# Attention tail of a four-layer network: values taken from the scores' product, concepts of both chunks turned at once, and last scores in two row groups

**Profile.** How to read it: one execution, slowest core, us unless ns; L and a number is a source line. 1 busy time by engine, 2 the same in 40 slices (tenths; PEclk the granted TensorE clock), 3 DMA queues, 4 the chain that set the end, 5 groups by cost and what they waited for, 6 DMA issues and landing times.

```text
span 123.0 us, 1993 instructions
## 1 busy us (share of the span) xinstructions
PE 116.0 (94%) x709; PEld 99.6 (81%) x709; DVE 77.2 (63%) x242; ACT 51.6 (42%) x146; POOL 16.6 (14%) x27
## 2 busy tenths in 40 slices
PE   6999989999999999899979999999999999999991
PEld 6978868778689799899968886888999977676880
DVE  1679384688997886699533334493446765934641
ACT  4231959973422622101321010126764554658730
POOL 5009991000000000000000000024000030620000
PEclk9999999999999999999999999999999999999599
DMA  3999920000000000000000000000000000000022
GB/s 101 262 379 430 433 90 5 0 0 3 0 0 0 3 5 0 0 0 0 5 0 0 0 0 3 5 0 0 0 0 0 5 0 0 0 0 0 0 89 87
DMA packets 3033, 5.86 MB, mean 48 GB/s; under 512 B 464, under 2 KB 2640, under 8 KB 2896
## 3 DMA queue, kind: packets, MB, share of 16 engines
q1 hardware_dynamic: 2880, 5.73, 13.1%
q10 hardware_dynamic: 144, 0.01, 0.1%
HBM read 5.21 MB, written 0.52 MB: 47 GB/s over the span
## 4 chain that ended last, share of the span: by engine, by line
PE 80%; DVE 8%; ACT 7%; issue 2%; DVEq 0%; ACTq 0%
PE bank L949 13%; PE bank L967 8%; PE bank L1033 6%; PE bank L1026 4%; PE bank L1357 4%; PE bank L1230 3%; PE bank L1346 3%; PE bank L1284 3%; PE bank L1304 3%; PE bank L1296 3%; PE bank L1074 2%; PE bank L1339 2%; PE bank L1336 2%; PE bank L1314 2%; PE bank L1327 2%
## 5 line engine op out<-in xcount | busy, mean ns | idle before, releaser
L321 POOL TENSOR_TENSOR att_s<-xc,x 128x256 f32<-128x256 f32 x3 | 2.2, 725 | 64.9 <-DVE xc L849 64.9
L862 DVE TENSOR_REDUCE nmax<-bank 128x2 f32<-128x512 f32 x8 | 5.5, 692 | 5.7 <-PE bank L1284 3.1
L1026 PE MATMUL bank<-par,prob 128*128 128x128 f32 x48 | 8.0, 291 | 0.2 <-DVE prob L649 0.2
L1033 PE MATMUL bank<-spin 128*128 128x256 f32 x40 | 6.9, 342 | 1.2 <-DVE spin L533 1.2
L1026 PEld LDWEIGHTS bank<-par,prob 128*128 128x128 f32 x48 | 6.0, 152 | 2.0 <-issue 1.1
L1033 PEld LDWEIGHTS bank<-spin 128*128 128x128 f32 x40 | 6.4, 246 | 1.2 <-DVE spin L533 1.2
L327 POOL TENSOR_SCALAR att_c<-x,gbv 128x256 f32<-128x256 f32 x4 | 3.8, 953 | 20.5 <-DVE x L900 20.5
L949 PE MATMUL bank<-mixed_x,w_mix_cam 128*128 128x256 f32 x24 | 6.4, 384 | 0.0
L484 ACT COPY pt_sb<-bank 128x512 f32<-128x512 f32 x8 | 4.7, 586 | 4.1 <-PE bank L1026 4.1
L967 PE MATMUL bank<-mixed_s,w_mix_out_s 128*128 128x128 f32 x48 | 6.2, 275 | 0.0
L949 PE MATMUL bank<-mixed_x,w_raw_cam 128*128 128x256 f32 x24 | 6.2, 379 | 0.0
(11 more groups left out here) (238 smaller groups left out, 282.7 us busy)
## 6 DMA issues: line engine op xcount, KB each, us to landing
par<-in_late SPq DMA_DIRECT2D x1, 2029.5 KB, 9.4
wide_x<-in_x SPq DMA_DIRECT2D x2, 288.0 KB, 4.0
w_raw_sam<-in_w_sam SPq DMA_DIRECT2D x3, 192.0 KB, 4.0
w_raw_cam<-in_w_cam SPq DMA_DIRECT2D x3, 192.0 KB, 5.1
w_raw_out_s<-in_w_out SPq DMA_DIRECT2D x3, 192.0 KB, 5.2
w_raw_out_c<-in_w_out SPq DMA_DIRECT2D x3, 192.0 KB, 5.1
out<-y SPq DMA_DIRECT2D x4, 128.0 KB, 1.7
par<-in_early SPq DMA_DIRECT2D x1, 176.0 KB, 5.0
```

Source lines behind the costliest of these rows:

```text
L862: nc.vector.tensor_reduce(nmax[:, b, :], o[:, :].rearrange("p (i s) -> p i s", i=NCH), AX.X, ALU.max, negate=True).then_inc(ev["n_max"], 1)
L1026: m = nc.tensor.transpose(o[:, HW * j + P * i:HW * j + P * (i + 1)], prob[:, b, i, P * j:P * (j + 1)], ident)
L1033: mm(bank[k][:, 0:HW], spin[:, 0:P], spin[:, :], start=True, stop=True, skip_group_check=True)
```

**Timings so far.**

| | us |
|---|---|
| median of 3 runs | 129.65 (124.16, 129.65, 133.32) |
| the profiled execution | 124.77 |
| its span, first to last instruction | 123.0 |
| mean granted clock of TensorE | 0.986 of 2.4 GHz |

**Reference program.**

```python
# third layer, L = 16, 64 concepts
th, ph, g = conv1x1(x, w_theta), conv1x1(x, w_phi), conv1x1(x, w_g)     # 16 x 256 each
lat = softmax(th.T @ ph) @ g.T                                          # over 256 pixels
sa  = gamma_sa * conv1x1(lat, w_o) + x
enc = conv1x1(sa, w_theta)
lat2 = softmax(enc.T @ concepts.T) @ concepts                           # over 64 concepts
x3  = gamma_moca * conv1x1(lat2, w_o) + sa
# fourth layer, d = 16
q, k, v = conv1x1(x3, Wq) + bq, conv1x1(x3, Wk) + bk, conv1x1(x3, Wv) + bv
out = gamma * (v @ softmax(q.T @ k).T) + x3
```

**Patch.**

- The weights `w_g` are copied (by GpSimd, once) in front of the keys of each image, and the two score matmuls take 272 columns instead of 256. Their first 16 columns are the values of the chunk's pixels. `turn_values` goes; `copy_values` takes the columns out of PSUM, and it waits for the maximum too. The scores now lie in two banks, and the transposes behind them; since values come by even and odd pixels, the transposes take every second column.
- The exponents of both chunks' concepts lie side by side, 128 columns. One transpose turns them, and one matmul with a table of blocks (`con`, two blocks of 64 x 17, zeros beside them) gives both chunks' 34 columns.
- In the fourth layer queries and keys come twice from one projection, in four groups of 32 partitions (`w_qk3` widened to 128 columns, each 16 and 16 zeros). The scores of chunk 0 use rows 0 to 15, those of chunk 1 rows 32 to 47, and write different banks. The values are projected ahead of queries and keys, and the scores wait for the copied values too.
- The lists of steps of all three engines are new.

```diff
-        bank = [ctx.enter_context(nc.psum_tensor(f"bank{i}", [P, 512], F32)) for i in range(8)]
+        psum = ctx.enter_context(nc.psum_tensor("psum", [P, 8, 512], F32))
+        bank = [psum[:, i, :] for i in range(8)]
+        flat = psum[:, :, :].rearrange("p k s -> p (k s)")
...
+        def last_scores(b, i):
+            return flat[:, 2 * 512 * b + HW * (i + 1):2 * 512 * b + HW * (i + 2)]
...
+            pool.wait_ge(d_late, 16)
+            nc.gpsimd.tensor_copy(keys[:, :, 0:L], p1("w_g").unsqueeze(1).broadcast_to([P, B, L])).then_inc(ev["w_g_keys"], 1)
...
+            def copy_values(b):
+                act.wait_ge(ev["n_score"], b + 1)
+                act.wait_ge(ev["n_max"], b + 1)
+                nc.scalar.copy(gt[:, b, :, 0:L], psum[:, 2 * b:2 * b + 2, 0:L]).then_inc(ev["a_g_sb"], 1)
...
+                nc.scalar.copy(pt_sb[:, b, :, :].rearrange("p j (i s) -> p i j s", i=NCH),
+                               psum[:, 2 * b:2 * b + 2, HW:2 * HW].rearrange("p i (j s) -> p i j s", j=NCH)).then_inc(
+                                   ev["n_pt_sb"], 1)
...
-                nc.scalar.copy(pt2[:, b, :], bank[2 * b][0:NCON, 0:HW]).then_inc(ev["e_pt_sb"], 1)
+                nc.scalar.copy(pt2[:, b, :], bank[2 * b][:, 0:P]).then_inc(ev["e_pt_sb"], 1)
...
-            def turn_values(b):
-                pe.wait_ge(ev["x2_done"], b + 1)
-                for j in range(NCH):
-                    m = mm(bank[2 * b + 1][:, L * j:L * (j + 1)], x2[:, b, P * j:P * (j + 1)], p1("w_g"), start=True,
-                           stop=True)
-                m.then_inc(ev["a_g"], 1)
...
-                    m = mm(bank[2 * b][:, HW * i:HW * (i + 1)], pixels(x2, b, i), keys[:, b, :], start=True, stop=True)
+                    m = mm(bank[2 * b + i][:, 0:L + HW], pixels(x2, b, i), keys[:, b, :], start=True, stop=True)
...
+                        m = nc.tensor.transpose(bank[2 * b + i][:, HW + P * j:HW + P * (j + 1)],
+                                                prob[:, b, i, j:HW:NCH], ident)
...
-                for i in range(NCH):
-                    pe.wait_ge(ev["e_exp"], NCH * b + i + 1)
-                    m = nc.tensor.transpose(bank[2 * b][0:NCON, P * i:P * (i + 1)], prob2[:, b, i, :], ident)
-                m.then_inc(ev["e_tp"], 1)
+                pe.wait_ge(ev["e_exp"], NCH * (b + 1))
+                nc.tensor.transpose(bank[2 * b][:, 0:P], prob2[:, b, :], ident).then_inc(ev["e_tp"], 1)
...
+                mm(bank[2 * b + 1][:, 0:NCH * L1], pt2[:, b, :], p1("con"), start=True, stop=True).then_inc(ev["e_av"], 1)
...
-                mm(bank[2 * b + 1][0:GAP + L, 0:HW], p1("w_qk3"), x3[:, b, :], start=True,
-                   stop=True).then_inc(ev["n_proj"], 1)
...
+                mm(bank[2 * b + 1][:, 0:HW], p1("w_qk3"), x3[:, b, :], start=True, stop=True).then_inc(ev["n_proj"], 1)
...
                 pe.wait_ge(ev["n_qk"], 2 * (b + 1))
+                pe.wait_ge(ev["f_vt_sb"], b + 1)
                 for i in range(NCH):
-                    m = mm(bank[2 * b + 1][:, HW * i:HW * (i + 1)], q3[:, b, P * i:P * (i + 1)], k3[:, b, :],
-                           start=True, stop=True)
+                    r = slice(GAP * i, GAP * i + L)
+                    m = mm(last_scores(b, i), q3[r, b, P * i:P * (i + 1)], k3[r, b, :], start=True, stop=True)
                 m.then_inc(ev["n_score"], 1)
```

More of the change, by code:

```diff
@@ L498, in lead_bias @@
                 at = LATE_AT["bqk"][0]
[L499 to L502, removed]
[L504 to L506 removed]
+                n = NCH * GAP
@@ L508, in exp_last @@
+                nc.scalar.activation(q3[:, b, :], bank[2 * b + 1][0:n, 0:HW], ACT.Identity,
+                                     bias=par1[0:n, at:at + 1]).then_inc(ev["n_qk"], 1)
+                nc.scalar.activation(k3[:, b, :], bank[2 * b + 1][n:2 * n, 0:HW], ACT.Identity,
+                                     bias=par1[n:2 * n, at:at + 1]).then_inc(ev["n_qk"], 1)
             def exp_last(b):
-                exp_self(b, B)
+                act.wait_ge(ev["n_max"], B + b + 1)
+                for i in range(NCH):
+                    nc.scalar.activation(prob[:, b, i, :], last_scores(b, i), ACT.Exp, bias=nmax[:, b, i:i + 1],
+                                         accum_out=rsum[:, b, i:i + 1]).then_inc(ev["n_exp"], 1)
@@ L511, in turned_last @@
             def turned_last(b):
[L512 to L524, removed]
+                act.wait_ge(ev["n_tp"], B + b + 1)
@@ new lines, in _ @@
+            for step, b in ((project, 0), (scores, 0), (project, 1), (project, 2), (scores, 1), (turn_self, 0),
+                            (scores, 2), (apply_self, 0), (project, 3), (turn_self, 1), (out_self, 0),
+                            (turn_self, 2), (apply_self, 1), (scores_concepts, 0), (scores, 3), (out_self, 1),
+                            (apply_self, 2), (turn_concepts, 0), (scores_concepts, 1), (turn_self, 3),
+                            (apply_concepts, 0), (out_self, 2), (apply_self, 3), (turn_concepts, 1),
+                            (out_concepts, 0), (apply_concepts, 1), (scores_concepts, 2), (out_self, 3),
+                            (project_last, 0), (out_concepts, 1), (turn_concepts, 2), (scores_concepts, 3),
+                            (project_last, 1), (apply_concepts, 2), (scores_last, 0), (turn_concepts, 3),
+                            (out_concepts, 2), (apply_concepts, 3), (scores_last, 1), (project_last, 2),
+                            (out_concepts, 3), (project_last, 3), (scores_last, 2), (turn_last, 0), (scores_last, 3),
+                            (turn_last, 1), (apply_last, 0), (turn_last, 2), (apply_last, 1), (turn_last, 3),
+                            (apply_last, 2), (apply_last, 3)):
@@ L1407, in window, with twice @@
         return np.concatenate([z, w, z], axis=1)
+    def twice(u):
+        w = np.zeros(u.shape[:-1] + (NCH, GAP), f32)
+        w[..., 0:L] = u[..., None, :]
+        return w.reshape(u.shape[:-1] + (NCH * GAP,))
     def pack(table, values):
@@ L1444 @@
         b3_rows[WID * b, b, :] = g1("b3")
+    con = np.zeros((NCH, NCON, NCH, L1), f32)
+    for i in range(NCH):
+        con[i, :, i, 0:L] = g2("concepts")
+        con[i, :, i, L] = 1
     late = pack(LATE, {
```

129 lines of the change are left out of this document (61 added, 68 removed).

**Predicted.** TensorE, end to end from the third layer on, was taken as the bound. Steps saved, -5.55 us, plus waits, 3.1, gave -2.45 from 124.77: 122.3 us, own range 121.3 to 123.4, whole range 119.4 to 127.2.

**Effect.** The edit saved 3.2% of the run time.

| | before | changed |
|---|---|---|
| median of the runs, us | 127.21 (4 runs, 124.16 to 133.32) | 120.67 (4 runs, 120.1 to 121.25) |
| ratio of the undisturbed executions | | 0.9682, 95% interval 0.9624 to 0.9741 |
| profiled execution, us (its span) | 124.77 (123.0) | 120.35 (118.6) |
| mean granted clock in it | 0.986 | 0.998 |

Faster, by 3.2%.

A forecast was written before the change was run, and what follows sets the result against it.

The forecast's parts named there:

- rival 1: Near the end, TensorE's 3.4 us at half clock don't return, 1.5 us less: 120.8 us; chance 0.30.
- The sum: Whole kernel: -5.55 us of TensorE steps plus 3.1 us of waits, -2.45 us from the profiled 124.77: 122.3 us.
- Values, scores, concepts: TensorE, four images: values' step gone -1.05, wider scores +0.22, concepts turned at once -0.44, concepts applied -0.88 us.
- Shape of the array: TensorE: 17 fewer changes of the used part of the array at 0.15 us, -2.55; bounds -1.7 to -3.4.
- The count, 25 and 8: Changes of the used part of TensorE's array along the step order: 25 before the change, 8 after.
- the term of 2.55: Saving from 17 fewer changes of the used part of TensorE's array, 0.15 us each.
- Row groups: Fourth layer's last scores in two row groups: one pass of 0.21 us saved per image, -0.85 in all, bounds 0 and -1.7.
- Passes start in program order: both of the first matmul, then both of the second: Last scores: only the second and third passes lie beside each other, so one pass of 0.21 us is saved per image.
- Waits: TensorE waiting for other engines' answers in the new order: 3.1 us back, with 0.83 and 1.3 us the largest.
- The new wait for the copied values: Ahead of the fourth layer's last scores: costs nothing where the copy runs beside the key projection, 0.43 against 0.37 us.
- the half-clock stretch: Near the end, TensorE ran 3.4 us at 1.2 GHz, costing 1.5 us; the forecast let it return.
- Rivals 2 to 4: Row groups not overlapping, 123.8 to 124.4, or waits eating all, 124.8 (together 0.21); clock staying low, 127.3 us (0.07).

The follow-up runs named there:

- the row of 0.947: Kernel before, unchanged, all its executions grouped by clock: the 11 at mean granted clock 0.947 took 129.52 to 130.77 us, 13.6 us of it at half clock.
- three moves: Changed kernel with third normalisation ahead of first output sum, fourth values' copy ahead of its queries and keys, second turned copy ahead of last exponents: 119.66 us.
- two other orders: Changed kernel with only the third normalisation moved ahead of the first output sum, 120.36 us; and with that plus two moves in ScalarE's list, 119.66 us.

**Why the prediction was right, and where it was off.**

The time, 120.67 us, lies in the range, and the sign and most terms are as forecast. The case that came in is rival 1 (120.8, chance 0.30), not the forecast (122.3, chance 0.42). That its figure lies so near is in part luck: it has two errors that partly cancel, one on the clock and one on the change (below, "The sum").

- **Values, scores, concepts.** As costed in the main. The scores take 0.92. The transpose takes 0.15 to 0.16, and 0.26 behind scores over 16 rows (0.11 forecast); the applied concepts 0.14 where nothing is waited for (0.22 forecast). Undoing the values costs 1.25 (-1.05 + 0.22 forecast), undoing the concepts 1.4.
- **Shape of the array.** Right for the projection in the new order (0.88 against a forecast 0.86). Taken alone the wide projection gives 0.9 in its steps and not 4 x 0.34, because the change moves on to the step behind; counting the changes along the order, as the sum did, takes account of that. The count, 25 and 8, is right by the traces. No run undoes all 17 changes, so the term of 2.55 as a whole isn't measured.
- **Row groups.** The term that was mis-sized: -0.21 each, measured -0.42 (1.05 to 0.63). The step that failed is "Passes start in program order: both of the first matmul, then both of the second", and with it the one pass saved; the records show them in pairs, two saved. The Trainium skill's rule (page "TensorE: Matmul & The Clock Gate", section "Part 3: Packing small matmuls") says that such matmuls run concurrently, and here the trace agrees: two passes start together at 103.4, and the two matmuls take 0.63. The sum by that rule was 0.85 lower, and the four steps took 1.7 less together where -0.85 was taken.
- **Waits.** 0.83 and 1.3 were forecast ahead of the fourth projection and the third turning: 0.83 and 1.29. The fourth `apply_self` waits 0.25 (0.28), the two `apply_concepts` 0.18 and 0.12 (0.19 each), the second projection about 0.3 (0.28). The copy of `w_g` on GpSimd is 64 columns in all, not an image; it took 0.23 us at 18.6, far ahead of the sums, and cost nothing.
- **The new wait for the copied values** was costed at nothing, "where the copy runs beside the key projection". That condition holds for three images. For the fourth the copy stands behind queries and keys in ScalarE's list, and TensorE idles 0.33 us for it.
- **The sum.** Both layers' TensorE part went from 38.46 us (81.89 to 120.35) to 34.11 (81.83 to 115.94), -4.35. The prediction put the half-clock stretch at 1.5, which leaves -2.9 where -2.45 was forecast; 0.85 more from the row groups and 0.4 less from the forgotten wait would make the difference. But the 1.5 adds up TensorE's steps and lets them follow each other without a wait. In the trace of before ScalarE ends the copy for the second `apply_last` at 115.92 us. The stretch didn't delay that copy: it stands behind the fourth exponents, and their scores had ended at 113.66, at full clock. The step itself started at 116.92.

```profile
115.34 0.58 ACT L484 COPY pt_sb<-bank 128x512 f32<-128x512 f32 x1
```

So at full clock it could have started about 1.0 earlier and no more (an estimate from these times): the stretch cost 1.0, and at equal clock the change gave -3.4. The executions at full clock agree, 124.06 (a single one) against 120.67. The forecast took TensorE of before to run end to end at full clock too, and missed the 0.5 us that it would have waited there; rival 1 had 0.5 too much for the clock and some 0.9 too little for the change.

- **The clock.** This is where the ranking failed. The forecast let the half-clock stretch return, because TensorE would idle more. It saw what stood ahead of the fall (scores over 16 rows, transposes), but put the idle time on the scale against the change; the runs show that the clock falls with the 16-row scores while TensorE is busy throughout, and that it stayed up through 0.57 and 1.03 us of idle time. That the long executions lose their time to the clock as well, and that the change would bring the medians 5% apart, was left open in the text and could have been asked: the mean clock of 0.986 was known, and 129.65 fits the row of 0.947.
- **Rivals 2 to 4** fell: the groups do overlap, the turned copies take 0.586 as before, no execution of the changed kernel has a clock below 0.997, and the waits took back 3.3 us, not 5.5.

What stays open is why the same kernel runs 0, 3.4, 7, 13.6 or 20.5 us at half clock from one execution to the next, and why the clock stays up with two row groups.

**What to carry to other kernels.**

Where executions of one kernel differ by several per cent, compare their mean granted clock before anything else; if it differs, look for steps that keep TensorE busy with few rows of its array, and try padding their contraction with zeros or putting them into several row groups, which both kept the clock up here. Count TensorE's steps with the changes of the used part of the array between them, and then lay the lists of all engines against each other: a step that stands directly behind the one whose result it needs by way of another engine waits for the whole round trip (0.83 us here), and moving entries of a list gives part of such waits back (1.1 us for three moves).

**What the runs showed of the hardware that was not expected.**

- Two fp32 matmuls in two row groups, writing two banks, have their passes side by side in pairs: 0.63 us for the two, 1.05 in one row group.
- The mean granted clock of the kernel before was 0.986 or less in 32 of 33 executions; in its two traces it falls to half in the fourth layer, while PE is shown busy without a break. With the last scores over 64 rows, 48 of them zeros, at the same length, it was 1.00 in all eight (four of the kernel before with a wide projection, four of the changed one). With two row groups of 16 it was 0.997 or more in all 24 (eight of the changed kernel, four each of the two other orders and of the kernels with values or concepts apart).
